# Cross-attention with an FP4 feed-forward block: keep-busy products cut at both ends, epsilon add and one grid product moved

## What was changed

`keep_busy(48)` is added at the first step. The later keep-busy products begin one or two steps later, at step -1 or -2 where they began at -2 or -3. The keep-warm products, on from step 32 to the last step 39 before, stop after step 36. The epsilon add of the layer norm is placed ahead of `masks()`. For grid 32 the last product (`gq`) is placed behind `G_SCALED` of grid 33, and grid 33 writes its scale to a tile of its own, `g_scale_end`. ("B" is 32, "TAIL" 31.)

```diff
+        g_scale_end = sb("g_scale_end", [P, G // QB], F32)
...
             def grid(n, k):
                 at, q = cols(n), cols_q(n)
-                grid_step(k, g_in[:, at], g_scale[:, q], g_inv[:, q], g_scaled[:, at], g_abs[:, at], g_shifted[:, at],
-                          g_grid[:, at], grid_vec, n + 1, (gq_pool, n), (grid_abs, n + 1))
+                scale = g_scale if n <= B else g_scale_end
+                free = (gq_pool, n) if n <= B else None
+                grid_step(k, g_in[:, at], scale[:, q], g_inv[:, q], g_scaled[:, at], g_abs[:, at], g_shifted[:, at],
+                          g_grid[:, at], grid_vec, n + 1, free, (grid_abs, n + 1))
...
-                if n == 0:
-                    masks()
                 n = t + 6
                 if in_norms(n):
...
                     nc.vector.tensor_scalar(ln_var[:, :], ln_mv[:, :, 1], LN_EPS, None, ALU.add).then_inc(eps_vec, 1)
+                if n == 0:
+                    masks()
...
                 if in_grid(n):
                     grid(n, G_GRID)
-                if TAIL <= n < B + H_LAG:
+                if n == TAIL or n == B + 1:
                     grid_last(n)
...
                 if TAIL <= n < B + H_LAG:
                     grid(n, G_SCALED)
+                if n == B + 1:
+                    grid_last(B)
...
             def step(t):                      # TensorE
+                if t == -7:
+                    keep_busy(48)
...
-                if t >= B + 0:                # at all four places of keep_warm(8)
+                if B + 0 <= t < B + 5:
                     keep_warm(8)
...
-                if -2 <= t < 3:               # behind the turn of Q with the maxima
+                if -1 <= t < 3:
                     keep_busy(10)
...
-                if -3 <= t < 3:               # behind the turn of Q
+                if -1 <= t < 3:
                     keep_busy(10)
...
-                if -2 <= t < 2:               # behind the second scores
+                if -1 <= t < 2:
                     keep_busy(10)
...
-                if -3 <= t < 2:               # behind the turn of K
+                if -2 <= t < 2:
                     keep_busy(10)
```

More of the change, by code:

```diff
@@ L601, in grid_last @@
                 wait(dve, gq_turned, n)
-                nc.vector.tensor_tensor(blocks(gq[:, at]), blocks(g_grid[:, at]), each_block(g_scale[:, q]), ALU.mult).then_inc(gq_pool, 1)
+                nc.vector.tensor_tensor(blocks(gq[:, at]), blocks(g_grid[:, at]), each_block((g_scale if n <= B else g_scale_end)[:, q]),
+                                        ALU.mult).then_inc(gq_pool, 1)
             def w_step(*stages):
@@ L819, in step @@
                     weigh(n % 2)
-                if t >= B + 0:
+                if B + 0 <= t < B + 5:
                     keep_warm(8)
```

## What the kernel has to compute

```python
# x (32,128,128), ctx (32,128,256), seq_len (32,1), key bias (128,); 16 heads of 8
x = x + xattn(ctx, layernorm(x), b, seq_len)   # K, V = split(ctx); softmax(Q K^T / sqrt(8) + b + mask) V
x = x + ffn(layernorm(x))
# ffn: every product has both operands quantised to FP4 by blocks of 16
def fp4_quant_dequant(x):
    scale = max(max(abs(block)) / 6, 1e-12)
    return nearest_grid_value(block / scale) * scale   # 0, .5, 1, 1.5, 2, 3, 4, 6 with sign
h = silu(fp4_linear(x, w_gate)) * fp4_linear(x, w_up)  # 128 -> 352
return fp4_linear(h, w_down)                           # 352 -> 128
```

## Where the time went without the edit

| | |
|---|---|
| device time, median of 3 runs | 267.11 us |
| profiled execution: its time / its span | 267.19 us / 265.4 us |
| granted TensorE clock, mean of the span | 0.987 |
| busy: PE / DVE / ACT / POOL | 95% / 87% / 81% / 74% |
| chain of waits at the end: PE on the keep-warm products (L784) | 2.4% of the span |
| copy of the turned rows, `gq_t` (L420) x34 | 584 ns each |
| store of two batches, issue to landing | 1.8 us (median of 16) |
| last VectorE add into `x_all` (L702) | 259.84 us, 0.29 us long |

### Its profile

The page is one execution under the profiler, slowest core; times in us unless marked ns, Lnnn a source line. Parts: engine busy times, 40 slices in busy tenths (PEclk is TensorE's granted clock), DMA queues, the critical chain, the costliest instruction groups (busy, mean ns, idle before and its releaser), DMA issues. The chain is left out here.

```text
span 265.4 us, 9766 instructions
## 1 busy us (share of the span) xinstructions
PE 251.3 (95%) x3455; PEld 199.5 (75%) x3455; DVE 232.2 (87%) x587; ACT 215.6 (81%) x426; POOL 195.7 (74%) x420
## 2 busy tenths in 40 slices
PE   4499997999999999999999999999999999997989
PEld 4498886667777777777777777777777777676789
DVE  5548558999999999999999999999999999868870
ACT  2337679999999999999999999999999998764320
POOL 3635847888888888888888888988888886655000
PEclk9779999999999999999999999999999999999999
DMA  4999000000000000000000000000000000000000
GB/s 117 312 316 294 2 4 1 2 0 2 4 22 2 22 4 22 0 25 4 22 0 22 5 22 1 22 4 23 0 22 4 23 0 23 2 23 0 20 22 22
DMA packets 11583, 9.56 MB, mean 36 GB/s; under 512 B 720, under 2 KB 10768, under 8 KB 11536
## 3 DMA queue, kind: packets, MB, share of 16 engines
q1 hardware_dynamic: 11536, 8.95, 11.4%
HBM read 6.85 MB, written 2.10 MB: 34 GB/s over the span
## 5 line engine op out<-in xcount | busy, mean ns | idle before, releaser
L748 PEld LDWEIGHTS s_ps<-k_rows,q_rows 26*128 26x128 f32 x512 | 33.9, 187 | 21.1 <-ACT k_rows L420 15.6
L738 PE MATMUL rows_ps<-ident_f,q_split 128*128 128x128 f32 x256 | 40.7, 282 | 4.6 <-POOL q_split L335 3.9
L748 PE MATMUL s_ps<-k_rows,q_rows 26*128 26x128 f32 x512 | 42.9, 285 | 1.6 <-ACT k_rows L420 1.2
L656 DVE TENSOR_REDUCE neg_max<-s_ps 128x8 f32<-128x1024 f32 x32 | 39.0, 1217 | 5.9 <-PE s_ps L748 5.9
L752 PE MATMUL st_ps<-qm_rows,k_rows 28*128 28x128 f32 x512 | 42.5, 283 | 0.0
L708 DVE TENSOR_REDUCE neg_max<-s_ps 128x8 f32<-128x1024 f32 x32 | 38.9, 1215 | 1.0 <-PE s_ps L748 1.0
L738 PEld LDWEIGHTS rows_ps<-ident_f,q_split 128*128 128x128 f32 x256 | 28.2, 142 | 10.9 <-issue 6.1
L771 PE MATMUL o_ps<-probs,v_pad 128*32 128x128 f32 x1024 | 34.6, 276 | 0.8 <-ACT probs L454 0.8
L454 ACT ACTIVATE probs<-st_ps 128x1024 f32<-128x1024 f32 x32 | 32.8, 1026 | 2.0 <-PE st_ps L752 1.9
L752 PEld LDWEIGHTS st_ps<-qm_rows,k_rows 28*128 28x128 f32 x512 | 33.5, 185 | 1.2 <-issue 1.2
L526 ACT ACTIVATE probs<-st_ps 128x1024 f32<-128x1024 f32 x32 | 32.8, 1026 | 0.7 <-PE st_ps L752 0.7
(11 more groups left out here) (95 smaller groups left out, 619.1 us busy)
## 6 DMA issues: line engine op xcount, KB each, us to landing
kv_all<-in_ctx_dram SPq DMA_DIRECT2D x1, 3072.0 KB, 19.7
out_dram<-x_all SPq DMA_DIRECT2D x16, 128.0 KB, 1.8
kv_all<-in_ctx_dram SPq DMA_DIRECT2D x1, 768.0 KB, 6.8
x_all<-in_x_dram SPq DMA_DIRECT2D x1, 384.0 KB, 5.0
kv_all<-in_ctx_dram SPq DMA_DIRECT2D x1, 256.0 KB, 3.6
w_raw<-in_L_ffn_w_down_dram SPq DMA_DIRECT2D x1, 176.0 KB, 4.2
x_all<-in_x_dram SPq DMA_DIRECT2D x1, 128.0 KB, 2.1
w_raw<-in_L_ffn_w_gate_dram SPq DMA_DIRECT2D x1, 128.0 KB, 3.4
```

The lines of the kernel that those rows point to most:

```text
L656: nc.vector.tensor_reduce(neg_max[:, 0:HC], scores, AX_X, ALU.max, negate=True).then_inc(max_vec[MAX0], 1)
L738: last = nc.tensor.transpose(rows_ps[:, i, :], src[:, 4 * i:4 * i + 4].rearrange("p h s d -> p (h s d)").bitcast(F32), ident_f[:, :])
L748: last_s = nc.tensor.matmul(s_ps[:, e, i, :], q_rows[at, n % 2, i, :], k_rows[at, n % 3, i, :], start=True, stop=True)
```

## Forecast, written ahead of the run

The start was taken as bound by one chain from x statistics to first scores, not throughput; the end by 96 products outlasting the last store. 267.1 - 4.0 (front) - 1.6 (end: -2.9 + 1.3) = 261.5 us, range 259.5 to 264.6.

## Measured

New time over old: 0.9847, so faster.

The changed kernel takes 0.9847 of the time of the kernel before (95% interval 0.9821 to 0.9873), which is 263.0 us on 267.11 us. This ratio leaves out the executions that lie over 1.5% above the fastest of their kernel, and here that matters: the median of all 20 executions is 265.1 us (261.69 to 267.66), against 267.32 us (266.16 to 268.44) for 20 of before.

| granted clock, mean of the span | executions | time |
|---|---|---|
| 1.000 | 2 | 261.7 and 262.1 us |
| 0.993 | 5 | 263.0 to 263.1 us |
| 0.987 | 3 | 264.2 to 264.4 us |
| 0.981 | 6 | 265.8 to 266.1 us |
| 0.974 | 4 | 267.2 to 267.7 us |

A forecast was written before the change was run, and what follows sets the result against it.

The forecast's parts named there:

- The front: Kernel start: earlier epsilon, 48 products filling the gap and 20 fewer before the K turn bring first scores forward; -4.0 us.
- The moved product: Kernel end: grid 32's last product starts later, delaying g_abs and the last down product; costs about 1.3 us.
- The end cut: Kernel end: the 96 products outlast the last store; without them the next limit is 2.9 us lower.
- The 0.53 us that the forecast let the last g_in gain: Kernel end: the moved product leaves the chain before the last g_in, -0.53 us.
- the turn was to come 1.7 us earlier: Kernel start: power done before the signs, so slope at about 6.3 us, not 8.1, and first turn near 8.5 us.
- I expect the clock to stay at 2.4 GHz: Kernel start: 48 products last until about 8.2 us and fill TensorE's idle gap, so the clock does not fall.
- The other side: Fill up to 30 us: clock falls later, stays at 1.2 GHz, costs 3 to 4 us; about 269 us; slower: 0.03.

The follow-up runs named there:

- the product put back: The changed kernel with the last product of grid 32 back in its old place and one scale tile for all grids: 261.53 us median, ratio 0.9784.
- the gap filled: The changed kernel with 32 more keep-warm products at step 35, ahead of the wait for the moved product: 263.94 us median of six executions, ratio 0.9882.

## Review

### Why the prediction was right in its direction and 1.5 us too low

The forecast was 261.5 us, faster, with a range of 259.5 to 264.6 us; the ratio gives 263.0 us, inside it, and the median of all twenty executions is 265.1 us, outside it. **The main cause of the measured gain is two independent parts of like size.** With the keep-warm products of the last three steps cut and nothing else changed, the kernel took 264.36 us against 267.43 (ratio 0.9886). With the front part alone, the epsilon add and the keep-busy products, it took 264.53 us against 267.43 (0.9887). The front in turn is for the most part the epsilon add: moved alone, it took the kernel from 267.84 to 264.93 us (0.9915). Both parts together, without the moved product, give 261.53 us (0.9784; the product of the two ratios is 0.9774). The moved product then gives back a part: 0.9847 and 0.9824 in two measurements of the whole change.

- **The end cut, forecast at 2.9 us: right.** The 96 products of 5.52 us outlasted the last store; without them the time fell by 3.1 us, to where the store ends.
- **The moved product, forecast to cost 1.3 us: right in sign and mechanism, 0.1 to 0.2 us small.** The step was that ScalarE's order has the row copy of grid 32 ahead of the last g_abs, so that whatever delays the product delays g_abs. With the clock at 2.4 GHz in both traces, the last add came 1.48 us later with the product moved than with it in its old place (0.07 us of it from the start of the trace), and at a granted clock of 0.993 the executions lie 1.5 us apart (263.0 to 263.1 us against 261.50 and 261.55 us). The 0.53 us that the forecast let the last g_in gain did not come: g_in stood idle for 0.55 us and waited for a down product instead. The forecast also missed that the move leaves TensorE idle for 2.0 us. In the changed kernel's trace the clock fell after that, the six products of one down step took 1.52 us instead of 0.91, and the last down product lost 2.72 us (0.78 us ahead of before at 247 us, 1.94 us behind it at the end), of which 1.4 us is the move and the other 1.3 us came with the clock. How many executions pay this second part isn't shown: with the gap filled by 32 products the clock held there in the trace, and the times did not separate from those of the whole change.
- **The front, forecast at 4.0 us: the term that was mis-sized.** Alone it gave 2.9 us (264.53 us against 267.43). Two steps of it failed. First, the turn was to come 1.7 us earlier, near 8.5 us, and came 1.0 us earlier, at 9.18 us: the scaled Q is made by ScalarE, whose order has a copy of the mask parts ahead of it, and that copy waits for VectorE to finish the masks, whatever was done for the epsilon. Second and larger, "I expect the clock to stay at 2.4 GHz" failed. The clock was up for the first turn: in all four traces with the 48 products and 0.6 to 1.7 us of idle time behind them it takes 0.66 us, where with 30 products and 2.5 to 3.9 us of idle time it takes 1.11 or 1.12 us (the runs don't separate the count from the idle time). But the clock did not stay up. Where it did, the forecast nearly holds: the front alone took 263.3 us with a granted clock of 1.000, 4.1 us under the median of before, and the whole change 261.7 and 262.1 us. But only 3 of 10 executions of the one and 2 of 20 of the other had that clock. In the profiled execution of the change the clock fell to 0.50 near 11 us and was back near 17 us, and only 0.78 us of lead was left. In the three other traces with the same start (the front alone, the product put back, the gap filled) it held at the start, the lead was 3.8 to 3.9 us, and it fell near 39 or 40 us, in the fill of the pipeline, which cost 1.2 to 1.3 us. What makes it fall there isn't shown.
- **What in the front carries the gain.** The epsilon add moved alone gave 2.3 us by its ratio (0.9915) and a steady lead of 2.41 us in its trace. The whole front gave 0.9887; the two intervals overlap, so the 48 products and the cut of the later ones are not shown to add much to the median. Where the clock holds they do add: the lead is 3.8 us with them up to 40 us. Behind the fall at 40 us it is 2.57 us, 0.16 us more than with the epsilon add alone.
- **The other side** that the forecast named, a clock low up to 30 us and 269 us, did not happen; a weaker form of it did: in the slowest of its twenty executions the changed kernel took 267.66 us, as much as before.

The Trainium skill ("TensorE: Matmul & The Clock Gate", "What's actually happening") says that "the default state is throttled, and activity releases the throttle", and that the same kernel meets the change of clock at another place from run to run, as it depends on where the monitor stands when the kernel starts. The traces here agree on both. The first keep-busy products run at about half-clock pace: with 30 of them ahead of the first turn they take 3.13 to 3.38 us, where later 20 take 1.29 us. And four traces whose programs are the same up to step 32 took 4.24, 4.79, 5.08 and 5.30 us for the same 48 first products and lost time in different stretches, one from 11 to 17 us and three between 38 and 44 us; one kernel's executions spread from 261.7 to 267.7 us.

### What to carry to other kernels

Products that keep the clock up must end before the last store does: what outlasts the last store is paid in full (here 3.1 us, of 5.52 us of products). When an instruction is moved to take it off one engine's path, follow its result through the in-order programs of the others: here a product of 0.53 us moved later on VectorE held a ScalarE instruction back by 1.4 us and left TensorE idle for 2 us. And a forecast that rests on the clock holding in a stretch with idle gaps should be given as two cases, since one profiled execution shows only one of them.

### What the runs showed of the hardware

The granted clock in the profile can miss a low stretch. With the end cut alone, the windows of the start show it at 1.00:

```profile
9.00:12.00 3.00, 1.81 (x13) 1.76 (x14) 2.62 (x7) 1.19 (x5) 2.32 (x6) 1.00 1.08 336
12.00:15.00 3.00, 3.00 (x27) 2.94 (x25) 0.00 (x0) 0.99 (x3) 2.16 (x6) 1.00 1.06 291
```

but in the timeline of the same trace the products run at half-clock pace (the first turn 1.11 us, where it takes 0.61 to 0.66 us at full clock), and at full-clock pace from 16 us on:

```profile
3.18 3.38 PE L779 MATMUL up_ps<-ident_b 128*128 128x128 bf16 x30 [3.18 <-POOL q_split L309]
...
10.19 1.11 PE L738 MATMUL rows_ps<-ident_f,q_split 128*128 128x128 f32 x4 [3.62 <-POOL q_split L335]
11.09 2.34 PE L779 MATMUL up_ps<-ident_b 128*128 128x128 bf16 x20
...
16.18 1.29 PE L779 MATMUL up_ps<-ident_b 128*128 128x128 bf16 x20
```

So the duration of a known product is the surer witness, and the column of clocks in the table of results is a guide and no proof. The Trainium skill ("TensorE: Matmul & The Clock Gate", "Seeing it yourself") warns that the recorded clock events are unreliable; this trace agrees.

One execution of the changed kernel, its program untouched, took 1271 us. Its chain of waits is 99% TensorE, and a block of sixteen keep-warm products that takes 0.89 us on the chain elsewhere takes 5.29 us in it:

```profile
1250.11 5.29 PE s_ps L790 x16
```

Its busy times of VectorE and ScalarE are 245.7 and 228.5 us, against 232.8 and 215.5 us in the trace of 266 us, so nearly all of the loss is TensorE's, at about a sixth of its speed; the granted clock was recorded as 1.00. One execution of the kernel before took 345.2 us. One fell on each kernel, and what causes them isn't shown.
